# Two score products at a time on two 32-row strips of TensorE, in the greatest-score stage of a graph kernel

## The chip, the cores and the metric

The kernel runs on one core of a Trainium2 chip. The metric is the device time of one execution in microseconds (us), from the first to the last instruction of the program; the time quoted for a kernel is the median of its runs.

## What is computed

A graph convolution with a residual is followed by a graph attention, whose result gates four small expert networks (two of the four for each node). The stage that the change touches finds, for every node and head, the greatest attention score among the edges that arrive there. The attention part of the reference, cut to what matters:

```
h = (x_flat @ W_gat).reshape(M, HEADS, NUM_EXPERTS)      # 4 heads
a_src = (h * att_src).sum(-1)
e = leaky_relu(a_src[src] + a_dst[dst], 0.2)
e_max = segment_max(e, dst)                              # the greatest score of a node
ee = exp(e - e_max[dst])
...
for ei in range(NUM_EXPERTS):                            # four experts, 256 -> 512 -> 256
    hh = gelu(x @ W1[ei] + b1[ei])
    out = out + g[..., None] * (hh @ W2[ei] + b2[ei])
```

There are 12,500 nodes and the edges are sorted by destination tile of 128 nodes. The leaky ReLU grows with its argument, so the stage needs only the greatest a_src of the edges of each node.

## The kernel before

The stage is the function greatest_scores. It takes the edges in 1192 chunks of 128 edges, 8 chunks (GROUP) to a group, 149 groups; a loop step on each engine handles one group, with the engines a step or two apart. The first 48 steps are written out in the program, the next ones are turns of a hardware loop whose body is 48 steps long (LOOP), and the last few are written out again.

For a group, GpSimd (POOL in the profile) gathers the table row of each edge's source with 8 indirect DMAs into `am_got`. A table row ends in three bf16 parts (PARTS) of the 4 head scores, 12 columns. VectorE (DVE) writes beside them the one-hot code of the edge's lane, which is the place of its destination among the 128 nodes of the tile: before the change in two digits, one of 8 and one of 16 values, so that 12 + 24 = 36 columns stand for an edge. TensorE (PE) transposes the 8 blocks of 128 edges by 36 columns into `am_side_ps`, and ScalarE (ACT) copies the result to `am_side_t`, one copy for a group. In the next step TensorE multiplies it with the constant `am_head`, 36 rows by 128 nodes for each head: the product holds, for each node (partition) and each edge (column), the edge's score if its lane is that node, and a huge negative number otherwise. There are 8 such score products to a group (two halves of 4 chunks by 4 heads), each of 512 columns, into the two buffers of `am_spread` in turn. VectorE reduces each with a maximum over the edges to `am_most` and, behind the eighth, updates `am_tops` for the 8 chunks' node tiles.

A score product waits for the reduction two units before it, which frees its buffer:

```
wait(pe, reduced, 8 * (step - 1) + unit - 1)
pe.matmul(spread[:, unit % 2].rearrange("p c q -> p (c q)"), head[:, h],
          side_t[:, (slot + 1) % 2, half * HALF * P:(half + 1) * HALF * P], ...)
```

TensorE's remaining time in the stage goes to three of the four expert networks. Behind each score product stand two expert matmuls of 256 columns in f32 (UNITS), 16 to a step, which make two blocks of eight: a "hide" (first layer, `ex_h_ps`, which ScalarE turns into `ex_hid`) or a "mix" (second layer, `ex_y_ps`, which VectorE takes with the bias into `ex_y`). The table OF_STEP repeats every three steps, and this text calls three such steps a cycle: the first step has two hides, the second a mix and a hide, the third two mixes. So VectorE, behind its eighth reduction, has no mix to take at the end of a first step, one at the end of a second, two at the end of a third. When the third mix is taken, SyncE stores 768 KB of `ex_y` to memory, and in the first step of a cycle ScalarE issues the load of the next tokens (`ex_ut`). VectorE's program order at a step's end is: take the mixes, 8 updates of `am_tops`, the code of the next group's edges into `am_got`, one load of 8 tile numbers into registers (line 102, which the timeline does not list; its time shows as "issue" idle time of VectorE), then the next step's first reduction. Every engine runs its own instructions in program order; semaphores alone tie them together.

Of the kernel before, what the change touches and what calls it, by code (L numbers as in the profile page):

```python
# [1374 lines left out]
def greatest_scores(nc, s, tab_d, number, place, chunk_tile, rows, nodes, experts, first_experts, last_expert, weights, C):  # L1375
# [7 lines left out]
    TURNS = 4  # L1383
    HIGH, LOW = 8, 16
    top_, own = nodes["top"], nodes["own"]
# [20 lines left out]
    with ExitStack() as ctx:  # L1406
        sb = lambda n, sh, dt: ctx.enter_context(nc.sbuf_tensor(f"am_{n}", sh, dt))
        ps = lambda n, sh, dt: ctx.enter_context(nc.psum_tensor(f"am_{n}", sh, dt))
        sem = lambda n: ctx.enter_context(nc.semaphore(f"am_{n}"))
        K = PARTS * HEADS + HIGH + LOW  # L1410

        got = sb("got", [P, SLOTS, GROUP, TABW + (HIGH + LOW) // 2], F32)
        index = sb("index", [P, SLOTS, GROUP], I32)
        high, low = sb("high", [P, NC], BF16), sb("low", [P, NC], BF16)
# [4 lines left out]
        digit = sb("digit", [P, 2], F32)  # L1419
        most = sb("most", [P, HEADS, GROUP], F32)  # L1420
        other = sb("other", [P, LOW], F32)

# [41 lines left out]
        @block.scalar  # L1464
        def _(act):
            act.wait_ge(numbered, 1)

            def fields(step, slot, i):
                turn = i * (LOOP // SLOTS) + slot // SLOTS
                wait(act, gathered[slot % SLOTS], 16 * GROUP * turn)  # L1470
                act.activation(index[:, slot % SLOTS], number[:, 0, bass.ds(step * GROUP, GROUP)],  # L1471
                               ACT.Copy).then_inc(indexed, 1)

            def body(step, slot, i):
                fields(step + AHEAD, slot + AHEAD, i)
# [12 lines left out]
            for k in range(AHEAD):  # L1488
                fields(k, k, 0)
            experts.load(act, 0, 0)  # L1490
            first_experts.loaded(act)
            run_steps(act, groups, body, unroll=LOOP, rounds=ROUNDS)

        @block.tensor
        def _(pe):
# [3 lines left out]
            last.then_inc(ready, 1)  # L1499
            pe.wait_ge(ready, 3)  # L1500
            first_experts.loaded(pe)

            def body(step, slot, i):
                units = list(expert_units(step, slot, i))
                if due(step, groups):
                    pe.wait_ge(gathered[slot % SLOTS], 16 * GROUP * (i * (LOOP // SLOTS) + slot // SLOTS + 1))
                    pe.wait_ge(coded, 2 * (step + 1))
                    wait(pe, copied_t, step - 1)
                    pe.nop(nofuse=True)
# [27 lines left out]
        def _(dve):  # L1537
# [3 lines left out]

            def digits(hi, lo, number):

                chain.step(dve.tensor_scalar(hi, number, float(LOW), None, ALU.is_ge))
                for k in range(2, HIGH):
                    chain.step(dve.scalar_tensor_tensor(out=hi, in0=number, scalar=float(k * LOW), in1=hi,
                                                        op0=ALU.is_ge, op1=ALU.add))
                chain.step(dve.scalar_tensor_tensor(out=lo, in0=hi, scalar=-float(LOW), in1=number,
                                                    op0=ALU.mult, op1=ALU.add))
            chain.put(dve.memset(head_n[:], 0.0))  # L1550
            digits(digit[:, 0:1], digit[:, 1:2], C["pidx"][:, 0:1])
# [4 lines left out]
            for k, width in enumerate((HIGH, LOW)):  # L1556
                chain.step(dve.tensor_scalar(other[:, 0:width], C["iota_f"][:, 0:width], digit[:, k:k + 1], None, ALU.is_equal))
                chain.step(dve.tensor_scalar(other[:, 0:width], other[:, 0:width], -NO_EDGE, NO_EDGE, ALU.mult, ALU.add))
                chain.step(dve.tensor_copy(head_n[:, :, at:at + width], other[:, 0:width].unsqueeze(1).to_broadcast([P, HEADS, width])))
# [3 lines left out]
            dve.tensor_copy(head[:].rearrange("k h n -> k (h n)"), side_ps[:, 0, 0:HEADS * P]).then_inc(ready, 1)  # L1563
            digits(high[:], low[:], place[:, 0, :])
            for g in range(TURNS):
# [4 lines left out]
            def body(step, slot, i):  # L1570
                if due(step, groups):
                    wait(dve, turned, step - SLOTS + 1)
                    chunks = bass.ds(step * GROUP, GROUP)
                    for number, first, width in ((high, TABW, HIGH), (low, TABW + HIGH // 2, LOW)):
                        dve.tensor_tensor(got[:, slot % SLOTS, :, first:first + width // 2].bitcast(BF16),
                                          C["iota_b"][:, 0:width].unsqueeze(1).to_broadcast([P, GROUP, width]),
                                          number[:, chunks].unsqueeze(2).to_broadcast([P, GROUP, width]),
                                          ALU.is_equal).then_inc(coded, 1)
                if due(step - 2, groups):
                    tiles = tiles_of(nc, dve, mybir.EngineType.DVE, chunk_tile, step - 2)  # L1580
# [554 lines left out]
```

## Time and profile before

| | |
|---|---|
| time, median of 3 runs (lowest to highest) | 7173.56 us (7168.74 to 7175.42) |
| time of the profiled execution | 7185.09 us |
| its span in the trace | 7183.3 us |
| mean granted TensorE clock, share of full speed | 0.815 |
| busy over the span: TensorE, VectorE, GpSimd, ScalarE | 73%, 64%, 60%, 20% |
| the score stage: first transposes to last reduction, from the span's start | 4323 us to 6246 us |

Busy shares over the whole span average stages with different limits; the part below looks at the stage alone. The profiled execution is 11.5 us above the median. A TensorE matmul appears as a weight load (PEld) and a matmul (PE); an f32 matmul appears as two of each. The times of consecutive matmuls overlap in the listing, so the distance between starts tells what one costs.

### The profile page before, as it was taken

To read this page: it belongs to the slowest core of one execution; us is meant where nothing else is said; L and a number is where in the kernel's file an instruction comes from. 1 tells how busy PE (TensorE), PEld (TensorE's weight loads), DVE (VectorE), ACT (ScalarE), POOL (GpSimd) and SP (SyncE) were. 2 spreads that over 40 slices of the span, in tenths; PEclk is the share of its full clock that TensorE was granted. 3 is DMA by queue.
4 is the path that set the end of the run, shared out by engine and by line. 5 is a ranking of instruction groups with operands and counts; after the bars stand their busy time and mean duration, and the time that the engine had idled before them with its cause. 6 is when DMAs were issued, how large, how long until landed. Compare 5 with 4: busy or idle time off the path is not lost. (4 is left out here: it accounts for less than half of the span.)

```text
span 7183.3 us, 120276 instructions
## 1 busy us (share of the span) xinstructions
PE 5272.1 (73%) x33053; PEld 3861.1 (54%) x33222; DVE 4607.7 (64%) x11535; ACT 1405.9 (20%) x3300; POOL 4316.4 (60%) x5214
## 2 busy tenths in 40 slices
PE   6778769984555555555555368999999999778856
PEld 5677757772444444444444265555555555466645
DVE  4788889994555555555555375665555555677767
ACT  0122234440000000000000012222222222255521
POOL 0255557776777777777777406666555555377730
PEclk9776668886777777777777759999999999888878
DMA  1111123333333333333334772111111114600038
GB/s 47 43 40 45 38 80 108 108 90 88 104 104 104 104 104 104 104 104 104 104 104 98 83 213 56 39 39 39 32 38 32 38 32 37 26 25 22 23 133 300
DMA packets 340080, 563.28 MB, mean 78 GB/s; under 512 B 87794, under 2 KB 243319, under 8 KB 331156
## 3 DMA queue, kind: packets, MB, share of 16 engines
q0 software_dynamic: 154224, 270.78, 18.7%
q1 hardware_dynamic: 113438, 230.30, 9.4%
q10 hardware_dynamic: 72066, 57.64, 2.6%
q8 instruction: 205, 3.36, 0.2%
q14 instruction: 147, 1.20, 0.1%
HBM read 451.86 MB, written 106.58 MB: 78 GB/s over the span
## 5 line engine op out<-in xcount | busy, mean ns | idle before, releaser
L1133 POOL DMA_INDIRECT ns_got<-xs_d,ns_index x1880 | 1796.6, 956 | 602.2 <-issue 549.0
L1156 PE MATMUL ns_part<-ns_got,ns_spread 128*128 128x256 f32 x3760 | 1367.3, 541 | 1064.6 <-DMA ns_got<-xs_d,ns_index 1016.4
L1156 PEld LDWEIGHTS ns_part<-ns_got,ns_spread 128*128 128x128 f32 x3760 | 1041.5, 284 | 1390.1 <-issue 1132.8
L1459 POOL DMA_INDIRECT am_got<-tab_d,am_index x1192 | 1135.5, 953 | 777.0 <-ACT am_index L1471 443.9
L1178 DVE TENSOR_TENSOR agg<-agg,ns_part 128x256 f32 x1880 | 792.7, 422 | 1110.0 <-PE ns_part L1156 996.4
L1585 DVE TENSOR_REDUCE am_most<-am_spread 128x4 f32<-128x512 f32 x1192 | 805.7, 690 | 785.3 <-PE am_spread L1520 668.5
L1965 PE MATMUL ex_h_ps<-ex_ut,ex_w 128*128 128x256 f32 x2368 | 743.3, 441 | 0.0
L1985 PE MATMUL ex_y_ps<-ex_w,ex_hid 128*128 128x256 f32 x2368 | 675.6, 408 | 0.6 <-ACT ex_hid L1976 0.6
L839 POOL DMA_INDIRECT rec_gnn<-g_grains,g_index x468 | 522.6, 1117 | 200.0 <-issue 140.1
L839 POOL DMA_INDIRECT rec_gat<-g_grains,g_index x288 | 375.2, 1303 | 331.1 <-ACT g_grains L865 252.8
L1965 PEld LDWEIGHTS ex_h_ps<-ex_ut,ex_w 128*128 128x128 f32 x2368 | 443.2, 208 | 190.7 <-issue 148.1
L1520 PE MATMUL am_spread<-am_side_t,am_head 36*128 36x512 bf16 x1192 | 481.7, 404 | 84.4 <-DVE am_most L1585 84.3
L1170 DVE TENSOR_SCALAR ns_spread<-iota_f,ns_field 128x128 f32<-128x128 f32 x1880 | 507.9, 363 | 11.1 <-issue 11.1
L1985 PEld LDWEIGHTS ex_y_ps<-ex_w,ex_hid 128*128 128x128 f32 x2368 | 404.2, 190 | 167.4 <-issue 113.5
L1143 ACT ACTIVATE ns_index<-gnn_turned 128x8 int32 (+1 forms) x235 | 48.9, 208 | 2260.1 <-DMA ns_got<-xs_d,ns_index 2259.8
L859 ACT ACTIVATE g_ahead<-g_pair_ps 128x512 bf16<-128x512 f32 x672 | 387.9, 597 | 502.9 <-PE g_pair_ps L909 498.8
L1976 ACT ACTIVATE ex_hid<-ex_h_ps,ex_b1c 128x256 f32<-128x256 f32 x592 | 248.0, 470 | 954.5 <-PE ex_h_ps L1965 951.9
L1710 POOL TENSOR_TENSOR as_accs<-as_accs,as_sums 128x20 f32 x1192 | 382.7, 350 | 51.0 <-POOL as_accs L1710 28.7
L937 PE MATMUL g_grid_ps<-g_load,g_one_lane 128*128 128x216 bf16 (+1 forms) x2688 | 330.8, 305 | 75.1 <-DVE g_load L1077 69.7
L1520 PEld LDWEIGHTS am_spread<-am_side_t,am_head 36*128 36x128 bf16 x1192 | 111.2, 93 | 476.7 <-DVE am_most L1585 349.0
L937 PEld LDWEIGHTS g_grid_ps<-g_load,g_one_lane 128*128 128x128 bf16 x2688 | 283.4, 127 | 107.3 <-issue 80.0
L909 PE MATMUL g_pair_ps<-g_match 99*128 99x128 bf16 x2688 | 281.1, 230 | 51.5 <-DVE g_match L1039 27.1
(334 smaller groups left out, 7601.4 us busy)
## 6 DMA issues: line engine op xcount, KB each, us to landing
g_keys<-bucket_gnn SPq DMA_DIRECT2D x52, 792.0 KB
y_d<-ex_y SPq DMA_DIRECT2D x49, 768.0 KB, 4.2
ns_got<-xs_d,ns_index POOLq DMA_INDIRECT x1880, 2.8
g_keys<-bucket_gat SPq DMA_DIRECT2D x32, 792.0 KB
co_y<-y_d SPq DMA_DIRECT2D x6, 3584.0 KB, 16.2
co_y<-y_d SPq DMA_DIRECT2D x8, 2688.0 KB, 12.3
am_got<-tab_d,am_index POOLq DMA_INDIRECT x1192
x_d<-rt_x ACTq DMA_DIRECT2D x14, 896.0 KB, 7.1
```

Source lines behind the costliest of these rows:

```text
L839: pool.indirect_dma_start(rec_d[s.name], bass.IndirectOffsetOnAxis(ap=index[:, slot % 2, j:j + 1], axis=0), grains[s.name][:, slot % 2, j ...
L859: act.activation(ahead[:, g % 4].rearrange("p c e -> p (c e)"), pair_ps[:, g % 4], ACT.Relu).then_inc(ordered, 1)
L937: last = pe.matmul(grid_ps[:, k % 2, 0:Q * GRID].rearrange("p (q g) -> p q g", q=Q), one_lane[:, k % 2, c // 2, :, c % 2], load[:, k % 2, ...
L1133: pool.indirect_dma_start(got[:, slot, g], None, xs_d, bass.IndirectOffsetOnAxis(ap=index[:, slot, g:g + 1], axis=0)).then_inc(gathered[sl ...
L1156: pe.matmul(part[:, g, 0:D], spread[:, slot % 2, g], got[:, slot, g], start=True, stop=True).then_inc(multiplied, 1)
L1170: dve.tensor_scalar(spread[:, slot % 2, g], C["iota_f"][:], field[:, slot, 0, g:g + 1], field[:, slot, 1, g:g + 1], ALU.is_equal, ALU.mult ...
L1178: dve.tensor_tensor(at, at, part[:, g, 0:D], ALU.add).then_inc(added, 1)
L1459: pool.indirect_dma_start(got[:, slot, g, 0:TABW], None, tab_d, bass.IndirectOffsetOnAxis(ap=index[:, slot, g:g + 1], axis=0)).then_inc(ga ...
L1520: pe.matmul(spread[:, unit % 2].rearrange("p c q -> p (c q)"), head[:, h], side_t[:, (slot + 1) % 2, half * HALF * P:(half + 1) * HALF * P ...
L1585: dve.tensor_reduce(most[:, h, half * HALF:(half + 1) * HALF], spread[:, unit % 2], AX.X, ALU.max).then_inc(reduced, 1)
L1965: last = pe.matmul(self.h_ps[:, f // 2, f % 2], weights.w1[:, k, half, f * P:(f + 1) * P], self.ut[:, slot, half], start=(half == 0), stop ...
L1985: last = pe.matmul(self.y_ps[:, odd, t], self.hid[:, odd, f, t * P:(t + 1) * P], weights.w2[:, k, f], start=(f == 0), stop=(f == self.FO - 1))
```

## The change

The lane is coded in three digits of 8, 4 and 4 values, so that an edge has 12 + 16 = 28 columns, which fits into 32 rows of TensorE's array. `am_side_t` and `am_head` are held twice, at partitions 0 to 27 and 32 to 59: ScalarE copies each transposed group twice, and VectorE copies the constant twice at the start of the stage. The score products are issued two at a time, unit 0 from the first set and unit 1 from the second, then four expert matmuls, and so on. A product still waits for the reduction two units before it. In the built program the product before had a tile of 64 rows at row 0 of the array; the pair has tiles of 32 rows, at rows 0 and 32.

```
-    HIGH, LOW = 8, 16
+    DIGITS = (8, 4, 4)
+    ROWS = 32
...
-        side_t = sb("side_t", [K, 2, GROUP * P], BF16)
+        side_t = sb("side_t", [2 * ROWS, 2, GROUP * P], BF16)
...
-        head = sb("head", [K, HEADS, P], BF16)
+        head = sb("head", [2 * ROWS, HEADS, P], BF16)
...
-                act.activation(side_t[:, slot % 2], side_ps[:, slot % 2], ACT.Copy).then_inc(copied_t, 1)
+                for tile in range(2):
+                    act.activation(side_t[tile * ROWS:tile * ROWS + K, slot % 2], side_ps[:, slot % 2],
+                                   ACT.Copy).then_inc(copied_t, 1)
...
-                for unit in range(8):
+                for unit in range(0, 8, 2):
                     if due(step - 1, groups):
-                        half, h = unit // HEADS, unit % HEADS
                         if unit == 0:
-                            pe.wait_ge(copied_t, step)
-                        wait(pe, reduced, 8 * (step - 1) + unit - 1)
-                        pe.matmul(spread[:, unit % 2].rearrange("p c q -> p (c q)"), head[:, h],
-                                  side_t[:, (slot + 1) % 2, half * HALF * P:(half + 1) * HALF * P],
-                                  start=True, stop=True).then_inc(spreads, 1)
-                    for n in range(UNITS * unit, UNITS * unit + UNITS):
+                            pe.wait_ge(copied_t, 2 * step)
+                        for tile in range(2):
+                            half, h = (unit + tile) // HEADS, (unit + tile) % HEADS
+                            at = slice(tile * ROWS, tile * ROWS + K)
+                            wait(pe, reduced, 8 * (step - 1) + unit + tile - 1)
+                            pe.matmul(spread[:, tile].rearrange("p c q -> p (c q)"), head[at, h],
+                                      side_t[at, (slot + 1) % 2, half * HALF * P:(half + 1) * HALF * P],
+                                      start=True, stop=True).then_inc(spreads, 1)
+                    for n in range(UNITS * unit, UNITS * unit + 2 * UNITS):
...
-            digits(high[:], low[:], place[:, 0, :])
+            digits([d[:] for d in digit_of], place[:, 0, :])
...
-                    for number, first, width in ((high, TABW, HIGH), (low, TABW + HIGH // 2, LOW)):
-                        dve.tensor_tensor(got[:, slot % SLOTS, :, first:first + width // 2].bitcast(BF16),
+                    first = PARTS * HEADS
+                    for d, width in zip(digit_of, DIGITS):
+                        dve.tensor_tensor(got[:, slot % SLOTS, :, TAB:].bitcast(BF16)[:, :, first:first + width],
...
```

The function digits, which splits all lanes at the start of the stage, is called once on the lanes of all edges (128 x 1192) and once on the 128 partition numbers. For a digit of n values it makes n - 1 comparisons over the whole list and one step that leaves the remainder; with two digits that is 7 + 1 instructions on the list, with three 7 + 1 + 3 + 1.

On TensorE a second step of a cycle stood so before (the transposes of the next group, then the score products of this one, `am_spread`, with the expert matmuls of a mix between them):

```order
L1511 MATMUL am_side_ps<-ident_b,am_got 36x128 x7
L1520 MATMUL am_spread<-am_side_t,am_head 128x512 [waits am_reduced,am_copied_t]
L1985 MATMUL ex_y_ps<-ex_w_0,ex_hid 128x256 [waits ex_taken,ex_active]
L1985 MATMUL ex_y_ps<-ex_w_0,ex_hid 128x256
L1520 MATMUL am_spread<-am_side_t,am_head 128x512 [waits am_reduced]
L1985 MATMUL ex_y_ps<-ex_w_0,ex_hid 128x256 x2
L1520 MATMUL am_spread<-am_side_t,am_head 128x512 [waits am_reduced]
L1985 MATMUL ex_y_ps<-ex_w_0,ex_hid 128x256 x2
```

The same place on TensorE with the change:

```order
L1515 MATMUL am_side_ps<-ident_b,am_got 28x128 x7
L1526 MATMUL am_spread<-am_side_t,am_head 128x512 [waits am_reduced,am_copied_t]
L1526 MATMUL am_spread<-am_side_t,am_head 128x512 [waits am_reduced]
L2000 MATMUL ex_y_ps<-ex_w_0,ex_hid 128x256 [waits ex_taken,ex_active]
L2000 MATMUL ex_y_ps<-ex_w_0,ex_hid 128x256 x3
L1526 MATMUL am_spread<-am_side_t,am_head 128x512 [waits am_reduced] x2
L2000 MATMUL ex_y_ps<-ex_w_0,ex_hid 128x256 x4
```

The second and fourth product moved ahead of two expert matmuls each; the second pair, which needs the reductions of the first two products, stands behind four expert matmuls, where the third product, which needs only the first reduction, stood before.

On VectorE the end of a step stood so before (the code of the next group's edges, the load of the tile numbers, the first reduction of the next step):

```order
L1603 TENSOR_TENSOR am_tops<-am_tops,am_most 128x4
L1575 TENSOR_TENSOR am_got<-iota_b,am_high 128x8x8 [waits am_turned]
L1575 TENSOR_TENSOR am_got<-iota_b,am_low 128x8x16
L102 TENSOR_LOAD chunk_tile_gat
L1585 TENSOR_REDUCE am_most<-am_spread 128x4 [waits am_spreads,am_topped]
```

The same place on VectorE with the change:

```order
L1618 TENSOR_TENSOR am_tops<-am_tops,am_most 128x4
L1589 TENSOR_TENSOR am_got<-iota_b,am_digit 128x8x8 [waits am_turned]
L1589 TENSOR_TENSOR am_got<-iota_b,am_digit 128x8x4 x2
L102 TENSOR_LOAD chunk_tile_gat
L1600 TENSOR_REDUCE am_most<-am_spread 128x4 [waits am_spreads,am_topped]
```

One instruction is added there, ahead of the load; nothing else moves on VectorE inside a step.

## Rows read from the trace of the kernel before

**Rows 1.** Windows: the whole stage, seven early cycles, six late cycles, one slow stretch.
```profile
core 0: us, PE busy (x) PEld busy (x) DVE busy (x) ACT busy (x) POOL busy (x), PEclk, DMA share, GB/s
4323.80:6246.20 1922.40, 1824.73 (x7113) 1025.24 (x7112) 1099.07 (x2823) 437.83 (x1039) 1122.16 (x1180) 0.94 0.25 36
4432.90:4684.80 251.90, 243.92 (x1010) 138.81 (x1009) 154.12 (x400) 61.68 (x147) 159.76 (x168) 1.00 0.19 39
5256.90:5495.80 238.90, 227.72 (x866) 127.35 (x865) 133.48 (x343) 52.88 (x126) 137.04 (x144) 0.91 0.17 35
...
5222.20:5229.00 6.80, 6.56 (x13) 3.48 (x14) 2.85 (x5) 0.84 (x2) 3.81 (x4) 0.50 0.19 18
```

**Rows 2.** Timeline of TensorE, second step of a late cycle: start, duration, work, idle before.
```profile
5233.73 0.62 PE L1511 MATMUL am_side_ps<-ident_b,am_got 128*36 128x128 bf16 x8
5234.29 0.39 PE L1520 MATMUL am_spread<-am_side_t,am_head 36*128 36x512 bf16 x1
...
5235.67 0.39 PE L1520 MATMUL am_spread<-am_side_t,am_head 36*128 36x512 bf16 x1
...
5245.33 0.62 PE L1511 MATMUL am_side_ps<-ident_b,am_got 128*36 128x128 bf16 x8
```

**Rows 3.** Timeline of TensorE, first step of an early cycle.
```profile
4468.91 0.62 PE L1511 MATMUL am_side_ps<-ident_b,am_got 128*36 128x128 bf16 x8
...
4470.85 0.39 PE L1520 MATMUL am_spread<-am_side_t,am_head 36*128 36x512 bf16 x1
...
4473.48 0.39 PE L1520 MATMUL am_spread<-am_side_t,am_head 36*128 36x512 bf16 x1 [1.19 <-DVE am_most L1585]
```

**Rows 4.** Timeline of TensorE, first step of a late cycle.
```profile
5256.92 0.62 PE L1511 MATMUL am_side_ps<-ident_b,am_got 128*36 128x128 bf16 x8
...
5258.85 0.39 PE L1520 MATMUL am_spread<-am_side_t,am_head 36*128 36x512 bf16 x1
...
5262.17 0.39 PE L1520 MATMUL am_spread<-am_side_t,am_head 36*128 36x512 bf16 x1 [1.87 <-DVE am_most L1585]
```

**Rows 5.** Timeline of VectorE over that same step's start.
```profile
5256.57 1.28 DVE L1993 TENSOR_TENSOR ex_y<-ex_y_ps,ex_b2r 128x512 f32<-128x512 f32 x2
...
5261.42 1.89 DVE L1585 TENSOR_REDUCE am_most<-am_spread 128x4 f32<-128x512 f32 x3 [2.12 <-issue]
```

**Rows 6.** Timeline of TensorE: experts alone (another stage), and two score products alone.
```profile
7083.25 3.62 PE L1985 MATMUL ey_y_ps<-ex_w,ey_hid 128*128 128x256 f32 x16
...
6230.19 0.60 PE L1520 MATMUL am_spread<-am_side_t,am_head 36*128 36x512 bf16 x2
```

**Rows 7.** Timeline of VectorE, second and third step of the cycle of rows 2.
```profile
5232.78 0.69 DVE L1585 TENSOR_REDUCE am_most<-am_spread 128x4 f32<-128x512 f32 x1 [0.69 <-PE am_spread L1520]
...
5234.94 0.23 DVE L1575 TENSOR_TENSOR am_got<-iota_b,am_high 128x64 bf16<-128x64 bf16 x1
5235.09 0.29 DVE L1575 TENSOR_TENSOR am_got<-iota_b,am_low 128x128 bf16<-128x128 bf16 x1
5235.90 1.29 DVE L1585 TENSOR_REDUCE am_most<-am_spread 128x4 f32<-128x512 f32 x2 [0.53 <-issue]
...
5247.64 2.11 DVE L1585 TENSOR_REDUCE am_most<-am_spread 128x4 f32<-128x512 f32 x3 [0.53 <-PE am_spread L1520]
```

**Rows 8.** Timelines of VectorE and TensorE at the start of the stage.
```profile
4310.41 0.45 DVE L1544 TENSOR_SCALAR am_high<-gat_lane 128x1192 bf16<-128x1192 bf16 x1
4310.89 8.57 DVE L1546 SCALAR_TENSOR_TENSOR am_high<-gat_lane,am_high 128x1192 bf16<-128x1192 bf16 x6
4319.49 1.40 DVE L1548 SCALAR_TENSOR_TENSOR am_low<-am_high,gat_lane 128x1192 bf16<-128x1192 bf16 x1
...
4322.88 1.01 PE L1511 MATMUL am_side_ps<-ident_b,am_got 128*36 128x128 bf16 x8 [12.85 <-DVE am_got L1575]
```

**Rows 9.** Timeline of ScalarE in the second step; of GpSimd, one gather of many.
```profile
5234.67 1.01 ACT L1478 ACTIVATE am_side_t<-am_side_ps 36x1024 bf16<-36x1024 bf16 x1
...
5257.18 0.95 POOL L1459 DMA_INDIRECT am_got<-tab_d,am_index  x1 [0.30 <-issue]
```

More of the change, by code:

```diff
@@ L1409, in greatest_scores @@
         sem = lambda n: ctx.enter_context(nc.semaphore(f"am_{n}"))
-        K = PARTS * HEADS + HIGH + LOW
-        got = sb("got", [P, SLOTS, GROUP, TABW + (HIGH + LOW) // 2], F32)
+        K = PARTS * HEADS + sum(DIGITS)
+        assert K <= ROWS
+        got = sb("got", [P, SLOTS, GROUP, TABW + sum(DIGITS) // 2], F32)
         index = sb("index", [P, SLOTS, GROUP], I32)
-        high, low = sb("high", [P, NC], BF16), sb("low", [P, NC], BF16)
-        side_t = sb("side_t", [K, 2, GROUP * P], BF16)
+        digit_of = [sb(f"digit{k}", [P, NC], BF16) for k in range(len(DIGITS))]
+        side_t = sb("side_t", [2 * ROWS, 2, GROUP * P], BF16)
         head_n = sb("head_n", [P, HEADS, K], BF16)
-        head = sb("head", [K, HEADS, P], BF16)
-        digit = sb("digit", [P, 2], F32)
+        head = sb("head", [2 * ROWS, HEADS, P], BF16)
+        digit = sb("digit", [P, 1 + len(DIGITS)], F32)
         most = sb("most", [P, HEADS, GROUP], F32)
-        other = sb("other", [P, LOW], F32)
+        other = sb("other", [P, max(DIGITS)], F32)
         tops = sb("tops", [P, TURNS, NT, HEADS], F32)
@@ L1506, in body @@
                     pe.wait_ge(gathered[slot % SLOTS], 16 * GROUP * (i * (LOOP // SLOTS) + slot // SLOTS + 1))
-                    pe.wait_ge(coded, 2 * (step + 1))
-                    wait(pe, copied_t, step - 1)
+                    pe.wait_ge(coded, len(DIGITS) * (step + 1))
+                    wait(pe, copied_t, 2 * (step - 1))
                     pe.nop(nofuse=True)
@@ L1540, in _, with digits @@
             dve.tensor_scalar(number[:, 0, :], number[:, 0, :], -1.0, float(NP), ALU.mult, ALU.add).then_inc(numbered, 1)
[L1542 to L1549, printed above, removed]
+            def digits(places, number):
+                left, value = number, P
+                for k, n in enumerate(DIGITS[:-1]):
+                    value //= n
+                    chain.step(dve.tensor_scalar(places[k], left, float(value), None, ALU.is_ge))
+                    for more in range(2, n):
+                        chain.step(dve.scalar_tensor_tensor(out=places[k], in0=left, scalar=float(more * value),
+                                                            in1=places[k], op0=ALU.is_ge, op1=ALU.add))
+                    chain.step(dve.scalar_tensor_tensor(out=places[-1], in0=places[k], scalar=-float(value), in1=left,
+                                                        op0=ALU.mult, op1=ALU.add))
+                    left = places[-1]
             chain.put(dve.memset(head_n[:], 0.0))
-            digits(digit[:, 0:1], digit[:, 1:2], C["pidx"][:, 0:1])
+            digits([digit[:, 1 + k:2 + k] for k in range(len(DIGITS))], C["pidx"][:, 0:1])
             for h in range(HEADS):
@@ L1555, in _ @@
             at = PARTS * HEADS
-            for k, width in enumerate((HIGH, LOW)):
-                chain.step(dve.tensor_scalar(other[:, 0:width], C["iota_f"][:, 0:width], digit[:, k:k + 1], None, ALU.is_equal))
+            for k, width in enumerate(DIGITS):
+                chain.step(dve.tensor_scalar(other[:, 0:width], C["iota_f"][:, 0:width], digit[:, 1 + k:2 + k], None, ALU.is_equal))
                 chain.step(dve.tensor_scalar(other[:, 0:width], other[:, 0:width], -NO_EDGE, NO_EDGE, ALU.mult, ALU.add))
-                chain.step(dve.tensor_copy(head_n[:, :, at:at + width], other[:, 0:width].unsqueeze(1).to_broadcast([P, HEADS, width])))
+                chain.step(dve.tensor_copy(head_n[:, :, at:at + width],
+                                           other[:, 0:width].unsqueeze(1).to_broadcast([P, HEADS, width])))
                 at += width
@@ L1562, in _ @@
             dve.wait_ge(ready, 2)
-            dve.tensor_copy(head[:].rearrange("k h n -> k (h n)"), side_ps[:, 0, 0:HEADS * P]).then_inc(ready, 1)
-            digits(high[:], low[:], place[:, 0, :])
+            for tile in range(2):
+                dve.tensor_copy(head[tile * ROWS:tile * ROWS + K].rearrange("k h n -> k (h n)"),
+                                side_ps[:, 0, 0:HEADS * P]).then_inc(ready, 1)
+            digits([d[:] for d in digit_of], place[:, 0, :])
             for g in range(TURNS):
@@ L1573, in body @@
                     chunks = bass.ds(step * GROUP, GROUP)
[L1574 to L1575 removed]
+                    first = PARTS * HEADS
+                    for d, width in zip(digit_of, DIGITS):
+                        dve.tensor_tensor(got[:, slot % SLOTS, :, TAB:].bitcast(BF16)[:, :, first:first + width],
                                           C["iota_b"][:, 0:width].unsqueeze(1).to_broadcast([P, GROUP, width]),
[L1577 removed]
+                                          d[:, chunks].unsqueeze(2).to_broadcast([P, GROUP, width]),
                                           ALU.is_equal).then_inc(coded, 1)
+                        first += width
                 if due(step - 2, groups):
```

2 lines of the change are left out of this document (1 added, 1 removed).

## Prediction

> **What bounds the kernel now.** I read the stage's windows first. Over 1922 us TensorE is busy for 1825, VectorE for 1099, GpSimd for 1122 [rows 1], so TensorE sets the pace and the question is what it spends beside its matmuls. Early cycles (those of the 48 steps written out, 15 of them) take 251.9 / 7 = 35.99 us at a granted clock of 1.00; late ones (33, in the loop) take 238.9 / 6 = 39.82 at 0.91, which is a mix of full speed, 2.4 GHz, and half, 1.2 GHz [rows 1].
>
> TensorE's timeline tells the steps apart. An undisturbed step is 5245.33 - 5233.73 = 11.60 us: 0.56 for the transposes and 8 units of 1.38, a unit being one score product and two expert matmuls, four records [rows 2]. Three such steps are 34.8 us, so early cycles lose 1.2 us and late ones 5.0. The loss lies in the first step of a cycle: the third product should start 1.38 behind the second, but starts 2.63 behind it in an early cycle and 3.32 in a late one, that is 1.25 and 1.94 late, released by VectorE [rows 3, 4]. VectorE is late there because it first has two mixes to take, then stands idle for 2.12 us at the load of the tile numbers, against 0.53 in other steps, before it reduces [rows 5, 7]. Behind a 1.94 us gap TensorE's clock falls (0.50 over 6.8 us [rows 1]); behind 1.25 it does not. The fall costs a late cycle 39.82 - 34.80 - 1.94 = 3.1 us.
>
> **What a pair saves.** Experts alone at full speed show what a unit holds: 16 records in 3.62 us, whose last lasts about as long as a score product, 0.39, so (3.62 - 0.39) / 15 = 0.216 for one [rows 6]. A second score product behind another adds 0.60 - 0.39 = 0.21 [rows 6, 2]. Then 4 x 0.216 + 0.21 = 1.07 of the 1.38 is work, and 0.31 goes into the passage from expert matmul to score product and back. With pairs the passage is made once for two products: 8 x 0.216 + 0.21 + 0.31 = 2.25, plus what the second product adds, against 2.76 for two units now.
>
> The second product's price is the one unknown that matters. From above it is 0.21, the row of two products on the same 64 rows of the array, one behind the other; from below nothing, when both run at once. I take 0.03. That row is of two products that need the same strip of the array, and the pair of the change does not: its operands lie on other partitions, its weights in another 32-row strip, its result in the other buffer. So I take a value near the lower end, and a pair period of 2.28. The Trainium skill's page "TensorEngine Tiling (Array Packing)", section "Key Properties", says that tiles run weight loads and matmuls independently, and that a change of tiling mode drains the engine. The 0.31 of the passage agrees with the second half; no run here shows the first. By the page the second product would cost next to nothing, by the row 0.21, and the sum would be the forecast or the second rival.
>
> **What the pairs cost.** The second pair's second product waits for the second reduction, not the first, and no longer has a unit of its own ahead of it. I follow the three steps, S being the start of a step's transposes.
>
> First step. Before, the third product came at S + 5.25 (late) and S + 4.57 (early) [rows 4, 3], 0.75 behind the start of the first reduction [rows 4, 5]. Another reduction adds (1.89 - 0.69) / 2 = 0.60 [rows 5, 7], and the third code instruction on VectorE 0.15, the distance of the two that stand there [rows 7]. So the second pair comes at S + 6.0 and S + 5.3. TensorE would be there at 0.56 + 2.28 = S + 2.84: it idles for 3.2 and 2.5 us. I let both cycles pay the clock's 3.1 us, since both gaps exceed the 1.94 behind which it falls. The step takes 6.0 + 3 x 2.28 + 3.1 = 15.9 us late, 15.2 early.
>
> Second step. VectorE's first reduction started at S + 2.17, its last of the step before at S - 0.95 [rows 2, 7]. Now the last pair starts at S - 2.28; a reduction starts 0.43 behind its product (the last product before, 5233.73 - 1.38 = 5232.35, to 5232.78), the next 0.60 later: S - 1.25. VectorE is 0.30 earlier, less 0.15 for the code, and the second pair may start at 2.17 - 0.15 + 0.60 + 0.75 = S + 3.37, against 2.84 wanted: a new wait of 0.53. The step takes 0.56 + 4 x 2.28 + 0.53 = 10.2 us.
>
> Third step. The first reduction started at 5247.64 - 5245.33 = S + 2.31 [rows 7, 2]; the same sum gives S + 3.51, a wait of 0.67, and 10.35 us.
>
> A late cycle comes to 36.45 us (3.4 less), an early one, with the same waits, to 35.75 (0.2 less): 33 x 3.4 + 15 x 0.2 = 115 us gained. So of the 4 x 0.48 us that pairs save in a step, VectorE's work at the step's end takes a part back.
>
> At the stage's start the second digit adds 0.45 + 2 x 1.43 + 1.40 = 4.7 us on VectorE (1.43 is 8.57 / 6), and the first transposes wait for VectorE now [rows 8], so nothing hides it. With the shorter instructions on the 128 partition numbers and the second copy of the constant I take 6 us.
>
> The second copy on ScalarE is about 1.0 us [rows 9] and I cost it at nothing: the copies feed products a whole step later, and ScalarE is busy for 438 of 1922 us [rows 1]. Without that cover it would be 1.0 us a step, 149 us. GpSimd's gathers are (0.95 + 0.30) x 8 = 10.0 us a step [rows 9], 30 us a cycle, below 36, so it does not bound. The net is 115 - 6 = 109 us: 7076 on the profiled 7185, and, the difference being what is forecast, 7173.6 - 109 = 7064 on the median of the runs.
>
> **The rivals.** First, the two products of a pair run one after the other, at 0.21 [rows 6]. The period is 2.46. The first step is 16.4 late and 15.8 early; VectorE is 0.48 earlier, the waits shrink to 0.17 and 0.31, the steps are 10.55 and 10.7. A late cycle is 37.65 (2.2 less), an early one 36.95 (1.0 more): 72 - 15 - 6 = 51 us gained, 7122. For it speaks that the trace has no two matmuls at once.
>
> Second, slower than before: the new waits of the second and third step drop the clock too. Each fall costs 3.1 x 48 = 149 us. The third step's alone turns 109 gained into 40 lost, 7213; both make 7362. Against it: at 1.25 us of idle early cycles kept full speed [rows 3, 1]. It decides from somewhere between 1.25 and 1.94; the third step's 0.67 would have to grow by over 0.6, say by a slower code or load on VectorE.
>
> Third, the clock's price in the first step is another. It is a mean over late cycles; the same gap could meet longer or shorter falls in cycles of another length. Half as much or half as much again is 1.55 x 48 = 74 us either way: 6990 to 7138. This is the width of the forecast itself rather than a case of its own.
>
> Fourth, nothing to be measured: the products run in sequence and the clock's falls cost a third more, 4.1 us each: 51 gained less 1.05 x 48 = 50 lost leaves 7173.
>
> **How the numbers follow.** The forecast (products at once, the clock falls once a cycle) has 0.60, its own range 6990 to 7138; the first rival 0.20; the second 0.09; no change 0.07; more gain than the range, if VectorE's load meets less traffic, 0.04. The range 6995 to 7150 leaves out the second and fourth rival and the ends. What a measurement tells from no change is about 0.2%, 14 us. Faster is the forecast, most of the first rival and the further gain: 0.79. Same is the fourth rival and a tail of the first, 0.10; slower the second rival and what still longer falls would make of the first, 0.11.
>
> **What would show it.** In the changed profile: score products of a pair starting within some 0.1 us of each other, not 0.21; pairs 2.28 us apart in the middle of a step; in each first step one gap of 2.5 to 3.2 us before the second pair, released by VectorE, in early cycles too, with a clock below 1.00 there; gaps of about half a microsecond in second and third steps; the first transposes some 6 us later. Pairs 2.46 apart would make it the first rival; a clock near half in second and third steps the second. The forecast is wrong where the first step's gap does not depend on the second reduction as I have it, or the falls last longer than 6.8 us.

## The result, and the profile after

The changed kernel takes 6989.81 us (median of 4 runs, 6983.99 to 6993.27) against 7174.49 of the kernel before (the three runs given above and one more): a ratio of 0.9739, 95% interval 0.9725 to 0.9753, 185 us less. The forecast was 109 us less, 7064, with a range down to 6995: the sign and the timing of the pairs came as forecast, the price of the clock and with it the size did not. The profiled execution took 6983.99 us, with a span of 6982.2.

The windows view of the changed kernel: early cycles (7), late cycles (6), then the stretch at half clock in the first step of one late cycle, and the stretch behind it.

```profile
core 0: us, PE busy (x) PEld busy (x) DVE busy (x) ACT busy (x) POOL busy (x), PEclk, DMA share, GB/s
...
4423.10:4648.50 225.40, 211.80 (x1009) 142.14 (x1009) 148.76 (x421) 84.55 (x168) 159.76 (x169) 0.98 0.20 43
4983.20:5191.30 208.10, 190.24 (x865) 126.06 (x864) 128.12 (x361) 72.46 (x144) 136.87 (x145) 0.94 0.19 40
4989.50:4992.90 3.40, 3.40 (x8) 2.40 (x8) 0.72 (x2) 0.00 (x0) 2.49 (x4) 0.50 0.14 11
4992.90:4997.40 4.50, 4.50 (x21) 3.06 (x20) 2.86 (x7) 1.68 (x4) 1.35 (x2) 1.00 0.06 6
```

An early cycle is 225.4 / 7 = 32.2 us against 35.99, a late one 208.1 / 6 = 34.7 against 39.82 [rows 1]. Late cycles have kept more of their clock, 0.94 against 0.91; early ones have lost a little, 0.98 against 1.00. The stretch at half speed shown here is 3.4 us long, where the one in [rows 1] was 6.8; each is one of many.

TensorE's timeline: the first step of that cycle, the start of its second, and below that its third step with the second, third and fourth pair, and the start of the next cycle:

```profile
4983.20 0.62 PE L1515 MATMUL am_side_ps<-ident_b,am_got 128*28 128x128 bf16 x8
4983.75 0.39 PE L1526 MATMUL am_spread<-am_side_t,am_head 28*128 28x512 bf16 x2
4984.07 1.99 PE L1980 MATMUL ex_h_ps<-ex_ut,ex_w 128*128 128x256 f32 x8
4988.48 0.39 PE L1526 MATMUL am_spread<-am_side_t,am_head 28*128 28x512 bf16 x1 [2.42 <-DVE am_most L1600]
4989.08 0.39 PE L1526 MATMUL am_spread<-am_side_t,am_head 28*128 28x512 bf16 x1 [0.21 <-DVE am_most L1600]
...
4997.49 0.62 PE L1515 MATMUL am_side_ps<-ident_b,am_got 128*28 128x128 bf16 x8
...
5007.57 0.62 PE L1515 MATMUL am_side_ps<-ident_b,am_got 128*28 128x128 bf16 x8
...
5010.48 0.39 PE L1526 MATMUL am_spread<-am_side_t,am_head 28*128 28x512 bf16 x1
5011.08 0.39 PE L1526 MATMUL am_spread<-am_side_t,am_head 28*128 28x512 bf16 x1 [0.21 <-DVE am_most L1600]
...
5013.32 0.39 PE L1526 MATMUL am_spread<-am_side_t,am_head 28*128 28x512 bf16 x2
...
5015.57 0.39 PE L1526 MATMUL am_spread<-am_side_t,am_head 28*128 28x512 bf16 x2
...
5017.81 0.62 PE L1515 MATMUL am_side_ps<-ident_b,am_got 128*28 128x128 bf16 x8
```

Two products stand in one row of 0.39 us, the length of a single one before [rows 2]: they run at once. In 450 of the 596 pairs the two starts are within 0.01 us of each other. Pairs are 5015.57 - 5013.32 = 2.25 us apart, against 2 x 1.38. And the gap of the first step has not gone: the second pair, wanted at about 4983.20 + 2.80, starts 5.28 behind the transposes and is complete 0.60 later, each product behind its own reduction. The next step's transposes follow at 4997.49, after 14.29 us; without the stretch at half clock it would take about 5.88 + 3 x 2.24 = 12.6.

VectorE in the same step (a view of its timeline) shows why, as before [rows 5]: two mixes, the updates, the code, 2.29 us of "issue" at the load of the tile numbers, and only then the reductions.

```profile
4982.58 1.41 DVE L2008 TENSOR_TENSOR ex_y<-ex_y_ps,ex_b2r 128x512 f32<-128x512 f32 x2
...
4985.02 0.43 DVE L1589 TENSOR_TENSOR am_got<-iota_b,am_digit 128x64 bf16<-128x64 bf16 x3
4987.73 2.48 DVE L1600 TENSOR_REDUCE am_most<-am_spread 128x4 f32<-128x512 f32 x4 [2.29 <-issue]
```

At the start of the stage the second digit stands where it was forecast (timeline of VectorE), and TensorE's first transposes come 3.5 us later than before [rows 8]. From VectorE's first instruction on the list to these transposes it takes 4326.34 - 4309.04 = 17.3 us, against 12.47 before, so the digits themselves cost 4.8; the stage's setup merely began 1.4 us earlier in this execution.

```profile
4309.04 0.47 DVE L1553 TENSOR_SCALAR am_digit<-gat_lane 128x1192 bf16<-128x1192 bf16 x1
...
4319.58 0.47 DVE L1553 TENSOR_SCALAR am_digit<-am_digit 128x1192 bf16<-128x1192 bf16 x1
4320.09 2.83 DVE L1555 SCALAR_TENSOR_TENSOR am_digit<-am_digit 128x1192 bf16<-128x1192 bf16 x2
4322.95 1.40 DVE L1557 SCALAR_TENSOR_TENSOR am_digit<-am_digit 128x1192 bf16<-128x1192 bf16 x1
...
4326.34 1.01 PE L1515 MATMUL am_side_ps<-ident_b,am_got 128*28 128x128 bf16 x8 [18.22 <-DVE am_got L1589]
```

Between the two profiled executions the span shrank by 201.1 us: 61 in 15 early cycles, 138 in 30 late cycles, 3.8 in the steps before them, less 3.5 at the start; the last 11 steps and what follows the stage differ by 3.

### The profile page after: what moved, and what is told of

Read it like the earlier page. It is cut to its first block and busy times, and to the rows that moved or that the text cites. A ratio compares the mean times of both kernels' runs of the same rounds, so it can differ in the third digit from the quotient of the medians.

```text
span 6982.2 us, 120946 instructions
## 1 busy us (share of the span) xinstructions
PE 5032.0 (72%) x33221; PEld 3873.1 (55%) x33222; DVE 4572.6 (65%) x11696; ACT 1568.5 (22%) x3449; POOL 4317.0 (62%) x5214
## 5 line engine op out<-in xcount | busy, mean ns | idle before, releaser
L1600 DVE TENSOR_REDUCE am_most<-am_spread 128x4 f32<-128x512 f32 x1192 | 759.8, 686 | 618.4 <-PE am_spread L1526 472.9
L1980 PE MATMUL ex_h_ps<-ex_ut,ex_w 128*128 128x256 f32 x2368 | 652.8, 423 | 0.0
L2000 PE MATMUL ex_y_ps<-ex_w,ex_hid 128*128 128x256 f32 x2368 | 596.5, 395 | 0.6 <-ACT ex_hid L1991 0.6
L1980 PEld LDWEIGHTS ex_h_ps<-ex_ut,ex_w 128*128 128x128 f32 x2368 | 465.7, 207 | 134.8 <-issue 73.8
L2000 PEld LDWEIGHTS ex_y_ps<-ex_w,ex_hid 128*128 128x128 f32 x2368 | 429.6, 191 | 116.1 <-issue 46.9
L1481 ACT ACTIVATE am_side_t<-am_side_ps 28x1024 bf16<-28x1024 bf16 x298 | 300.4, 1008 | 420.2 <-PE am_side_ps L1515 416.6
L1526 PE MATMUL am_spread<-am_side_t,am_head 28*128 28x512 bf16 x1192 | 296.4, 401 | 130.1 <-DVE am_most L1600 127.8
L905 PE MATMUL g_pair_ps<-g_not_before,ident_b 128*128 128x512 bf16 x672 | 277.4, 413 | 28.1 <-DVE g_match L1039 22.6
```

The costliest lines, as they stand in the source:

```text
L1600: dve.tensor_reduce(most[:, h, half * HALF:(half + 1) * HALF], spread[:, unit % 2], AX.X, ALU.max).then_inc(reduced, 1)
L1980: last = pe.matmul(self.h_ps[:, f // 2, f % 2], weights.w1[:, k, half, f * P:(f + 1) * P], self.ut[:, slot, half], start=(half == 0), stop ...
L2000: last = pe.matmul(self.y_ps[:, odd, t], self.hid[:, odd, f, t * P:(t + 1) * P], weights.w2[:, k, f], start=(f == 0), stop=(f == self.FO - 1))
```

## The experiments

The open question was why the clock cost less than forecast, and beside it what the two strips are worth. Theory: falls are short and, in early cycles, rarer because work in pairs is issued more densely behind the gap. Rivals: the two products at once do it; the lone product that splits the gap does it; the gap's length decides, and everything else is chance. How long TensorE runs at half speed in a cycle can be read from a stage's mean clock: twice what is missing to 1.00, times the time, by the number of cycles.

### Both products on one strip

```
-                            at = slice(tile * ROWS, tile * ROWS + K)
+                            at = slice(0, K)
```

> The changed kernel, but both products of a pair read the set at partitions 0 to 27, so both use the same 32-row strip of the array; the second copies are still made. Concurrency theory (the two products run at once in the changed kernel because they lie on two strips): the second product now costs about 0.21 us more, pairs are 2.45 us apart instead of 2.24, a late cycle is about 1.2 us longer and an early one about 1.8, 7055 us in all. If the strips have nothing to do with it, pairs stay 2.24 apart and the time at 6990. On the clock: if it is the two products at once that make the falls short (3.4 us in the changed kernel, 3.4 to 10.2 before), falls are long again and the time is nearer 7125; if it is the dense issue of pairs or the split gap, falls stay at 3.4.

7019.82 us, ratio to before 0.9793 (0.9766 to 0.9820). TensorE's timeline in a second step, and the windows of the 15 early and 30 late cycles:

```profile
5001.81 0.60 PE L1526 MATMUL am_spread<-am_side_t,am_head 28*128 28x512 bf16 x2
5002.35 1.99 PE L2000 MATMUL ex_y_ps<-ex_w,ex_hid 128*128 128x256 f32 x8
5004.27 0.60 PE L1526 MATMUL am_spread<-am_side_t,am_head 28*128 28x512 bf16 x2
...
4351.20:4866.80 515.60, 488.40 (x2161) 309.31 (x2160) 319.00 (x900) 182.31 (x360) 342.45 (x360) 0.96 0.19 43
4866.80:5926.90 1060.10, 986.25 (x4321) 622.11 (x4321) 647.64 (x1812) 364.65 (x720) 686.65 (x722) 0.96 0.21 40
```

The pair takes 0.60 again and the period is 2.46: it is the second strip, with the partitions that go with it, that makes two products run at once, and 0.21 is its price, as forecast for the first rival. The time misses the expectation by 35 us on the good side, for the most part because the clock falls less, not more, in late cycles: 2 x 0.04 x 1060 / 30 = 2.8 us of half speed a cycle, against 2 x 0.06 x 1050.9 / 30 = 4.2 with two strips and 2 x 0.08 x 1188.5 / 30 = 6.3 before. Only 8 of the 30 late cycles have a fall behind the gap, but seven of these begin within 0.3 us of the gap's end and last 10.2 us or, in one, 13.7. So two products at once are not what spares the clock. The windows of the same 30 cycles, of the changed kernel and of the one before:

```profile
4843.50:5894.40 1050.90, 953.77 (x4322) 630.72 (x4322) 643.25 (x1813) 362.27 (x720) 686.77 (x723) 0.94 0.22 40
```
```profile
4904.40:6092.90 1188.50, 1129.74 (x4322) 632.56 (x4321) 667.47 (x1711) 264.49 (x630) 685.04 (x720) 0.92 0.20 35
```

### One product at a time, on strips in turn

```
-                for unit in range(0, 8, 2):
+                for unit in range(8):
...
-                        for tile in range(2):
-                            half, h = (unit + tile) // HEADS, (unit + tile) % HEADS
+                        half, h, tile = unit // HEADS, unit % HEADS, unit % 2
...
-                    for n in range(UNITS * unit, UNITS * unit + 2 * UNITS):
+                    for n in range(UNITS * unit, UNITS * unit + UNITS):
```

> The changed kernel with three digits, both copies and 32-row tiles, but the products issued one at a time with two expert matmuls behind each, as before, on the two strips in turn. Theory that the gain is the pairing: units are 1.38 us apart as before, first steps have a gap of 1.2 (early) and 1.9 us (late) and falls of 3.4 to 10.2 us, and the time is that of the kernel before plus the later start of about 3.5 us, 7178 us. Rival that the smaller tile or fewer rows give something by themselves: units below 1.35 us and a time below 7130.

7196.24 us, ratio 1.0031 (1.0019 to 1.0044), 18 us above the expectation. Units are 1.38 us apart (5239.72 to 5241.10) and late cycles take 39.7 us for 39.6 before, so digits, tiles and copies without the pairs give nothing. Of the time above the kernel before, the digits account for the 4.8 us at the start; early cycles took 7.8 us more in the profiled execution, with a fall in 7 of 15 against 2, and the rest was not traced to a cause. A first step on TensorE, and the window of the stretch at half clock behind its gap:

```profile
5239.17 0.62 PE L1515 MATMUL am_side_ps<-ident_b,am_got 128*28 128x128 bf16 x8
5239.72 0.39 PE L1525 MATMUL am_spread<-am_side_t,am_head 28*128 28x512 bf16 x1
...
5241.10 0.39 PE L1525 MATMUL am_spread<-am_side_t,am_head 28*128 28x512 bf16 x1
5241.41 1.13 PE L1979 MATMUL ex_h_ps<-ex_ut,ex_w 128*128 128x256 f32 x4
5244.41 0.39 PE L1525 MATMUL am_spread<-am_side_t,am_head 28*128 28x512 bf16 x1 [1.87 <-DVE am_most L1599]
...
5245.70:5255.90 10.20, 10.20 (x21) 5.09 (x20) 2.77 (x4) 1.68 (x4) 2.87 (x3) 0.50 0.05 6
```

The gap is the 1.87 us of [rows 4], and the fall that begins 1.2 us behind it lasts 10.2 us. In the changed kernel the fall that began 1.0 us behind a gap of 2.42 us lasted 3.4. A shorter gap, nearly the same place, a fall three times as long: that speaks for the work behind the gap, which is what differs besides the cycle's length. It holds at this place alone. Over the late cycles' first steps of the kernel before and of this one, all 14 falls that begin 0.98 to 1.23 us behind the gap's end last 10.2 us, but all 16 that begin 0.5 to 0.97 behind it last 3.4, and 18 of 19 that begin within 0.3 us of it last 6.8. In the changed kernel the six that begin within 0.3 us of it last 6.8 too, and all 23 that begin later last 3.4.

### Both products wait for the later reduction

```
-                            wait(pe, reduced, 8 * (step - 1) + unit + tile - 1)
+                            wait(pe, reduced, 8 * (step - 1) + unit)
```

> The changed kernel, but both products of a pair wait for the later of their two reductions, so that the first no longer runs in the middle of the first step's gap. The pair is complete at the same moment, so work and waits are unchanged within 0.1 us a cycle. Theory that dense pairs behind the gap make the clock's falls short: falls stay at 3.4 us, the time within 10 us of 6990. Rival that the lone product, which splits the gap, makes them short: falls of 6.8 and 10.2 us return, 1.5 to 3 us more a cycle, 7060 to 7130.

6982.86 us, ratio 0.9730 (0.9706 to 0.9754), the changed kernel's within the uncertainty. TensorE's timeline has one undivided gap, and the window of the 30 late cycles has the clock of the changed kernel:

```profile
4977.25 1.99 PE L1980 MATMUL ex_h_ps<-ex_ut,ex_w 128*128 128x256 f32 x8
4982.27 0.39 PE L1526 MATMUL am_spread<-am_side_t,am_head 28*128 28x512 bf16 x2 [3.02 <-DVE am_most L1600]
...
4836.80:5888.10 1051.30, 920.28 (x4321) 623.35 (x4321) 649.42 (x1813) 361.84 (x720) 686.81 (x723) 0.94 0.21 40
```

The lone product in the gap is not the reason either.

### Longer gaps

VectorE clears an unused tile ahead of the first reduction of a first step, 128 x 360 (with both products on one strip) or 128 x 720 (with two):

```
+                    here = list(expert_units(step - 1, slot - 1 if slot else LOOP - 1, i if slot else i - 1))
+                    if len(here) == 2 and not any(u[0] for u in here):
+                        dve.memset(idle[:], 0.0)
```

> Both products of a pair on one strip, and VectorE clears an otherwise unused tile of 128 x 360 ahead of the first reduction of each first step, about 0.3 us, so that TensorE's gap there is as long as in the changed kernel (2.4 us against 2.15 on one strip). Theory that the gap's length alone decides whether the clock falls: late cycles, of which only 8 in 30 had a fall, now nearly all have one, 7045 to 7080 us. Theory that the length decides little and the place of the gap in time and the density around it decide: falls stay the exception in late cycles, 7020 + 45 x 0.3 = 7033 us.

7034.43 us, ratio 0.9795 (0.9771 to 0.9819). A first step of a late cycle on TensorE, and the window of the 30 late cycles:

```profile
5021.38 2.00 PE L1984 MATMUL ex_h_ps<-ex_ut,ex_w 128*128 128x256 f32 x8
5025.75 0.39 PE L1527 MATMUL am_spread<-am_side_t,am_head 28*128 28x512 bf16 x1 [2.37 <-DVE am_most L1604]
5026.34 0.38 PE L1527 MATMUL am_spread<-am_side_t,am_head 28*128 28x512 bf16 x1 [0.21 <-DVE am_most L1604]
5026.66 1.99 PE L1984 MATMUL ex_h_ps<-ex_ut,ex_w 128*128 128x256 f32 x8
...
4884.30:5941.50 1057.20, 975.14 (x4322) 618.19 (x4322) 653.48 (x1842) 364.77 (x720) 687.07 (x723) 0.97 0.21 40
```

The gap is that of the changed kernel, 2.37 against 2.42, and here TensorE keeps full speed behind it: the eight expert records take 1.99 us. The late clock is 0.97, 2 x 0.03 x 1057 / 30 = 2.1 us at half speed a cycle, with a fall in 8 of the 30, and the time is as the second theory had it, 7033. The gap's length alone does not decide.

> The changed kernel with a clear of 128 x 720 at the same place, about 0.6 us, so that the gap of the first step grows from 2.4 to 3.0 us. Prediction's reasoning (a longer gap brings falls at least as long as those of the kernel before, 3.1 us a cycle): falls of 6.8 us and more, 7060 to 7090 us. Theory that pairs behind the gap keep the falls short: 3.4 us as in the changed kernel, 6990 + 45 x 0.6 = 7017 us, a few more if early cycles no longer escape every second fall (+0.8 x 15 = 12).

7033.94 us, ratio 0.9801 (0.9778 to 0.9824), nearer to the second expectation (7017, or 7029 with fewer early escapes) than to the first (7060 to 7090): 12 of 15 early cycles have a fall here, 8 in the changed kernel, and 14 late falls last 6.8 us. The windows of two neighbouring late cycles' falls:

```profile
5007.00:5010.40 3.40, 3.40 (x8) 2.23 (x8) 0.65 (x2) 0.00 (x0) 2.56 (x3) 0.50 0.11 12
5041.20:5048.00 6.80, 6.80 (x16) 4.00 (x16) 2.99 (x5) 0.84 (x2) 4.14 (x5) 0.50 0.12 10
```

Falls of 3.4 and 6.8 us alternate: the 14 that begin between 0.5 us before the gap's end and 0.4 behind it are the long ones, those that begin later, mostly by 1 us, the short ones. None lasts 10.2. So neighbouring cycles of one kernel, with the same gap and the same work behind it, pay differently: the place at which the fall begins has a part in the price.

### The load moved away from the store

In the changed kernel and in the kernel before, the load of the tile numbers is moved behind a step's sixth reduction:

```
-                    tiles = tiles_of(nc, dve, mybir.EngineType.DVE, chunk_tile, step - 2)
                     wait(dve, topped, GROUP * (step - 2))
...
+                        if unit == 5:
+                            tiles = tiles_of(nc, dve, mybir.EngineType.DVE, chunk_tile, step - 2)
```

> The changed kernel with VectorE's load of the tile numbers moved from ahead of a step's first reduction to behind its sixth, where VectorE waits for TensorE anyway and the store of the experts' results has ended. Theory that the first step's gap is that load behind the store, and that the clock falls because of the gap: the gap shrinks from 2.5 to about 1 us, second and third steps lose their waits, the granted clock stays at 1.00, and a cycle comes down to what GpSimd's gathers allow, 30.2 to 30.6 us: 6820 to 6840 us. Rival that the wait only moves (the load is as long wherever it stands, or TensorE then waits for something else): 6950 to 6990.

6804.94 us, ratio 0.9479 (0.9455 to 0.9503): faster than both kernels, and 15 us under the range expected. The windows of the 15 early and 30 late cycles, and the timeline at a step's start:

```profile
4351.90:4798.20 446.30, 434.67 (x2161) 297.18 (x2161) 317.50 (x903) 182.21 (x360) 338.11 (x356) 1.00 0.22 49
4798.20:5717.20 919.00, 874.50 (x4320) 597.75 (x4321) 642.61 (x1812) 365.04 (x720) 693.44 (x729) 0.99 0.25 46
...
5009.32 0.61 PE L1515 MATMUL am_side_ps<-ident_b,am_got 128*28 128x128 bf16 x8 [0.59 <-DMA am_got<-tab_d,am_index]
```

Cycles of 29.8 and 30.6 us, the clock at 1.00 and 0.99, and TensorE now waits for the gathers, whose 8 x 1.25 us a step [rows 9] make 30 us a cycle. The load itself took 1.5 to 3.1 us, 2.2 in the median, in the first steps of the kernel before, and 0.60 in all others; behind the sixth reduction it takes 0.60 in every step. In the first steps two transfers are under way during it, the store of `ex_y` and the load of the next tokens; which of them makes it long was not tested.

> The kernel before, with VectorE's load of the tile numbers moved behind a step's sixth reduction and nothing else. Theory that the first step's gap is that load behind the store and that the clock falls only because of the gap: all steps take 11.6 us, a cycle 34.8 instead of 36.5 (early) and 39.6 (late), the granted clock is 1.00 in the stage, 15 x 1.7 + 30 x 4.8 = 170 us less: 7003 us. Then the whole of what the clock and the gap cost the kernel before is as large as what the change gained. Rival that the single units lose the clock without the gap too: falls remain, above 7060.

7013.81 us, ratio 0.9767 (0.9745 to 0.9789). The windows of early and late cycles:

```profile
4350.70:4872.30 521.60, 521.60 (x2161) 297.47 (x2160) 329.58 (x856) 132.16 (x315) 344.16 (x362) 1.00 0.19 42
4872.30:5921.90 1049.60, 1046.67 (x4322) 596.47 (x4321) 665.98 (x1711) 264.46 (x630) 684.97 (x721) 1.00 0.21 40
```

Cycles of 34.8 and 35.0 us, TensorE busy all but 3 us of the time, and no fall behind a first step: the gap is the load's, and the falls are the gap's. Moving one load is worth 2.3%, nearly as much as the whole change, and on top of the change another 2.7% (0.9479 / 0.9739).

### Pairs without digits, and pairs on one strip without the gap

> The kernel before, two digits and one copy, with the products in pairs on the same 64 rows. Theory that issue in pairs is most of the change and the strips little: pairs 2.46 us apart, cycles as with both products on one strip (34.4 early, 35.3 late), 7020 us within 10. Rival that the 32-row tiles, the shorter code or the second copy matter: more than 15 us away from 7020.

The edit is the changed kernel's loop over pairs in the kernel before, with head[:, h] and side_t[:, ...] for both products. 7027.61 us, ratio 0.9778 (0.9754 to 0.9803): as on one 32-row strip, and within the 10 us of the expectation.

> The changed kernel with the load moved and both products of a pair on one strip. Without the gap TensorE sets the pace again: steps of 0.56 + 4 x 2.46 = 10.4 us, about 0.4 more in the first, 31.6 a cycle against 30.6 and 29.75 with two strips, where GpSimd set it: 6805 + 30 x 1.0 + 15 x 1.9 = 6863 us. So two products at once are worth some 58 us where the clock doesn't fall, against 30 in the changed kernel. Rival that the concurrency is worth nothing once GpSimd bounds: 6800 to 6815.

6872.35 us, ratio 0.9563 (0.9539 to 0.9586).

> The kernel before with pairs on 64 rows and the load moved; two digits, one copy. Theory that digits and copies cost only the start of the stage: as the changed kernel on one strip with the load moved, 6863 us or up to 8 less for the shorter start. Rival that the third code instruction and the second copy cost in the steps: more than 15 us less.

6868.83 us, ratio 0.9564 (0.9543 to 0.9585). The windows of the 30 late cycles, on one 32-row strip and on 64 rows:

```profile
4828.00:5784.40 956.40, 944.64 (x4322) 600.42 (x4322) 640.03 (x1807) 365.23 (x720) 689.10 (x724) 0.99 0.24 44
```
```profile
4818.20:5773.40 955.20, 943.75 (x4321) 601.58 (x4320) 641.13 (x1721) 264.98 (x630) 688.87 (x724) 1.00 0.24 44
```

31.9 and 31.8 us a cycle: the third code instruction and the second copy (ScalarE is busy for 365.23 us against 264.98 in these windows) cost nothing in the steps. Without the clock in play, two strips are worth 6872 - 6805 = 67 us, as far as GpSimd lets them; in the changed kernel as it stands they are worth 30. In part that is because pairs on one strip lose the clock less in late cycles, and in part because the new waits of the second and third step take back some of the overlap: a late second step is 10.19 us on average for 10.46 on one strip, 0.27 less where four pairs save 0.84.

## Why the prediction was wrong in size

**What bounds, and the place of the gap:** right. Moving the load took away the gap, the falls and 2.3% of the kernel before, so the late first steps are VectorE's, through the load of the tile numbers, and the clock fell because of the gap.

**The pair:** right. The period came to 2.25 against 2.28; that is the sum without any price for the second product, which costs 0.21 on a shared strip. The page "TensorEngine Tiling (Array Packing)" of the Trainium skill, section "Key Properties", says that different tiles can load weights and multiply in parallel: the traces agree, with 0.39 us for two products on two strips against 0.60 on one. The sentence on this page in the prediction names the second rival for products in sequence; it is the first.

**The steps:** the late second step was 10.08 us in an undisturbed cycle (4997.49 to 5007.57) for 10.2, the third 10.24 (5007.57 to 5017.81) for 10.35; their new waits are there, the second product of the third step's second pair at 5011.08, 3.51 behind the transposes, as computed. The second pair of the first step was complete 5.88 behind the transposes for 6.0. Early second and third steps, to which I gave the late ones' waits, took 9.74 and 9.93 on average instead of 10.2 and 10.35: 15 x 0.9 = 13 us.

**The step that failed** is "I let both cycles pay the clock's 3.1 us, since both gaps exceed the 1.94 behind which it falls". Late first steps took 14.3 us on average, 1.7 above the 12.6 without a fall, not 3.1; early ones 12.83, some 1.0 above the 11.9 of those that kept their clock, because every second early cycle escaped. 30 x 1.4 + 15 x 2.1 = 74 us of the 92 by which the sum missed the profiled execution, forecast at 7076 and measured at 6984. (On the medians the miss is 7064 - 6990 = 74; the profiled executions lay 11 us above theirs before and 6 below after.) The gap's length, by which I reasoned, is not what sets the price: with gaps of equal length the clock held in most late cycles on one strip and fell in nearly all on two, and single units behind a shorter gap had falls of up to 10.2 us. Nor is there a length between 1.25 and 1.94 us that parts falls from none: six early cycles of the single units fell behind gaps of 1.17 to 1.29 us, and early cycles of the changed kernel kept their clock behind gaps of up to 1.93. About 1 us behind the gap's end single units fall for 10.2 us and pairs for 3.4, so there work in pairs goes with the shorter fall; at the gap's end, and half a microsecond behind it, single units and the changed kernel's pairs pay alike. It is no full account: pairs on one strip have falls of 10.2 and more, at the gap's end. What decides where a fall begins was not separated, since each kernel has its own cycle length; it stays open, and so does why pairs on one strip escape more often than on two.

**Smaller terms.** I counted 33 late cycles; the last 11 steps, 152 us before and 151 after, are held up by gathers (TensorE waits 7 us for them before, 26 after) and gave nothing: 10 us less. The start cost 3.5 us for 6, and the steps ahead of the first whole cycle gained 3.8 that I had left out. The seven early cycles of [rows 1] held no fall, but 2 of the 15 did: they took 548.3 / 15 = 36.55 us on average for the 35.99 that I counted, which is 8 us more to gain. Together with the clock's 74 and the early steps' 13 that makes 74 + 13 - 10 + 2.5 + 3.8 + 8 = 91 of the 92.

**Rivals:** the third had named the term that failed, a price of the clock half or one and a half times as large, and put half of it at 6990; the stated range ended at 6995 and left that end out. The products in sequence, with the falls as forecast, were put at 7122 (the early cycle in that sum is 37.05 us and not 36.95, which is 1.5 us in all); run by themselves they gave 7020 to 7028, missed by the same term. That the new waits drop the clock too did not happen: with waits of 0.5 to 0.7 second and third steps kept full speed, except in two places: at the turn of the hardware loop, behind a wait of 3.2 us, and at the end of the last late cycle. ScalarE's second copy was hidden, as costed.

## What to carry to other kernels

A fall of TensorE's clock should be priced as a range, not by the fall seen before the change: behind gaps of 1.9 to 2.4 us TensorE ran at half clock for anything from nothing to 13.7 us, and the length of the gap did not order these. When a stall is found to be one instruction that coincides with a burst of another queue's traffic, moving that instruction is the first thing to try: here it was worth nearly as much as reshaping the matmuls (2.3% and 2.6%), and the two add. Issuing products of one shape together saved a passage between shapes even on one strip (2.46 us a pair for 2 x 1.38); a second strip added the overlap (2.25), as far as no other engine took over as the bound.

## What the hardware showed that I had not expected

In the last 11 steps a gather's packets take about ten times as long. The view of DMA queues over 80 us of the late cycles and over 80 us of the last steps, in the changed kernel:

```profile
q0 software_dynamic: 1696, 0.71, 10.1%
```
```profile
q0 software_dynamic: 1469, 0.61, 83.6%
```

1469 packets in 0.836 x 16 x 80 us are 0.73 us for one, against 0.08. The steps there take 13.7 to 14.0 us on average in all twelve kernels, and no change of TensorE's work shortened them. What is different about those gathers was not tried.
